# Folding a transformer layer's attention weights at the start of a kernel: transposes and wide low-rank products in place of matmuls against the identity

## What was changed

- The chunks of the query, key and value weights are transposed by TensorE transposes instead of float32 matmuls against the identity, into banks of their own.
- The low-rank terms are computed as products of 512 columns (256 and 256 for keys and values) into other banks. ScalarE copies them, scaled and reordered, to SBUF, and VectorE adds the transposed weight to them.
- The keys' and values' third is handled first, and its high and low parts are made at once; those of the two query thirds are made by VectorE between the first rope products. A projection waits for its own third only.
- The transposes of the low-rank B matrices come ahead of the transposes of x. The key and value weights are loaded ahead of the query weights, and the transfer of the 1 MB matrix `sel` is issued later.
- The output weight leaves the set-up. In periods 1 to 5 of attention batch 0 TensorE computes its low-rank term as two products of 512 columns and transposes the sum in eight pieces, VectorE adds and splits, ScalarE rounds. VectorE's copy of `sel` moves there too.

The diff, without the bookkeeping of SBUF places in front (`wo_raw` now lies over `wo_lo`, `wo_sum` over `o_hi`):

```diff
...
@@ -196,11 +198,10 @@
     small = sb("small", [P, 5, TT])
 
 
-    w_raw, b_raw, wo_raw = over(
+    w_raw, b_raw = over(
         at_probs,
         ("w_raw", [P, OCH, P], F32),
-        ("b_raw", [P, OCH + 1, RANK], F32),
-        ("wo_raw", [P, PAIRS * P], F32))
+        ("b_raw", [P, OCH + 1, RANK], F32))
     w_fold, sel_raw, sel_max_raw = over(
         at_k0 + 16384,
         ("w_fold", [P, 3, 512], F32),
@@ -210,7 +211,8 @@
     lora_b = o_flat[:, 0:(OCH + 1) * P].rearrange("p (o d) -> p o d", o=OCH + 1)
     lora_a = o_flat[:, 1792:1792 + 3 * P].rearrange("p (o d) -> p o d", o=3)
     oa_raw = o_flat[:, 2304:2304 + 1024]
-    wo_fold = o_t[:, 0:2, :]
+    wo_raw, = over(at_wo_lo, ("wo_raw", [P, 2, 512], F32))
+    wo_sum, = over(at_o_hi, ("wo_sum", [P, 2, 512], F32))
 
 
     ps_pair = [ctx.enter_context(nc.psum_tensor(f"ps_pair{i}", [P, 2, 512], F32)) for i in range(2)]
@@ -222,13 +224,23 @@
     ps_hidden = half_bank[0:2]
     ps_weight = half_bank[2:4] + [ps_sum[:]]
     ps_y = [ps_out, ps_post]
+    FOLD_ORDER = (2, 0, 1)
+    turned_bank = {2: half_bank[0], 0: half_bank[1], 1: half_bank[2]}
+    rank_bank = {2: ps_sum[:], 0: ps_out[:], 1: ps_post[:]}
 
 
     ident_loaded = sem("ident_loaded")
     const_loaded = sem("const_loaded")
     b_loaded = sem("b_loaded")
     w_loaded = sem("w_loaded")
+    wq_loaded = sem("wq_loaded")
+    lora_loaded = sem("lora_loaded")
     wo_loaded = sem("wo_loaded")
+    folded = sem("folded")
+    wo_pe = sem("wo_pe")
+    wo_act = sem("wo_act")
+    wo_dve = sem("wo_dve")
+    sel_loaded = sem("sel_loaded")
     set_pe = sem("set_pe")
     set_act = sem("set_act")
     set_dve = sem("set_dve")
@@ -369,6 +381,7 @@
     X_STATS, X_NORM = 13, 14
     INV_HI = 1
     SPREAD = 2
+    WO_RANK, WO_TURN = 1, 3
     O_SPLIT = 5
     O_PROJ = 6
     Y_COPY, Y_NORMED = 14, 15
@@ -447,10 +460,10 @@
         sp.dma_start(b_raw[:, 12, :], oB).then_inc(b_loaded, 16)
         sp.dma_start(cos_sb[:], cos_t).then_inc(const_loaded, 16)
         sp.dma_start(sin_sb[:], sin_t).then_inc(const_loaded, 16)
-        sp.dma_start(sel_raw[:], sel_d).then_inc(const_loaded, 16)
         sp.dma_start(sel_max_raw[:], sel_m_d).then_inc(const_loaded, 16)
         sp.dma_start(one_hot[:], one_hot_d).then_inc(const_loaded, 16)
         sp.dma_start(low_rows[:], low_rows_d).then_inc(const_loaded, 16)
+        sp.dma_start(sel_raw[:], sel_d).then_inc(sel_loaded, 16)
         sp.dma_start(router_sb[:], router_w).then_inc(loaded_small, 16)
         sp.dma_start(router_bias[:], router_b.partition_broadcast(P)).then_inc(loaded_small, 16)
         sp.dma_start(bias_rows[0:EC, :], b1.rearrange("(c e) h -> c (e h)", e=EPC)).then_inc(loaded_small, 16)
@@ -706,6 +719,10 @@
                 last = nc.scalar.activation(ps_post[:, t * P:(t + 1) * P], ps_post[:, t * P:(t + 1) * P], ACT.Identity,
                                             bias=y_shift[:, t:t + 1], scale=rstd[:, 1, t:t + 1])
             last.then_inc(y_normed, 1)
+
+        def round_wo(half):
+            act.wait_ge(wo_pe, half + 3)
+            nc.scalar.activation(wo_hi[:, 4 * half:4 * half + 4, :], ps_post[:].rearrange("p (a d) -> p a d", d=D), ACT.Copy).then_inc(wo_act, 1)
 
         def round_xe(c):
             act.wait_ge(prep_pe2, c.nth(ROUTE_PE, 1))
@@ -768,6 +785,8 @@
                     inverse_hi(b - 1)
                 if b > 0 and O_SPLIT <= r < O_SPLIT + PAIRS:
                     out_hi(b - 1, r - O_SPLIT)
+                if b == 0 and WO_TURN < r <= WO_TURN + 2:
+                    round_wo(r - WO_TURN - 1)
                 if t % 2 == 0 and t > 0:
                     copy_out(t // 2 - 1)
 
@@ -788,35 +807,29 @@
                 if n:
                     exponentials(n)
 
-        for n, a in enumerate((qA, kA, vA)):
-            act.dma_start(lora_a[:, n, :], a).then_inc(w_loaded, 16)
-        act.dma_start(oa_raw, oA).then_inc(w_loaded, 16)
-        act.dma_start(w_raw[:, 0:8, :], Wq.rearrange("(o p) d -> p o d", p=P)).then_inc(w_loaded, 16)
         act.dma_start(w_raw[:, 8:10, :], Wk.rearrange("(o p) d -> p o d", p=P)).then_inc(w_loaded, 16)
         act.dma_start(w_raw[:, 10:12, :], Wv.rearrange("(o p) d -> p o d", p=P)).then_inc(w_loaded, 16)
-        act.dma_start(wo_raw[:], Wo).then_inc(wo_loaded, 16)
+        for n, a in enumerate((qA, kA, vA)):
+            act.dma_start(lora_a[:, n, :], a).then_inc(lora_loaded, 16)
+        act.dma_start(w_raw[:, 0:8, :], Wq.rearrange("(o p) d -> p o d", p=P)).then_inc(wq_loaded, 16)
+        act.dma_start(oa_raw, oA).then_inc(lora_loaded, 16)
+        act.dma_start(wo_raw[:], Wo.rearrange("d (a c) -> d a c", a=2)).then_inc(wo_loaded, 16)
+
+        act.wait_ge(set_pe, 1)
+        for n in FOLD_ORDER:
+            nc.scalar.activation(lora_b[:, 4 * n:4 * n + 4, :], rank_bank[n][0:RANK, :], ACT.Copy, scale=LORA_SCALE)
+        nc.scalar.activation(lora_b[:, 12, :], half_bank[3][0:RANK, 0:P], ACT.Copy, scale=LORA_SCALE).then_inc(set_act, 1)
         x_hi(0)
-
-        act.wait_ge(set_pe, 1)
-        nc.scalar.activation(lora_b[:, 0:4, :], half_bank[0][0:RANK, :], ACT.Copy, scale=LORA_SCALE)
-        nc.scalar.activation(lora_b[:, 4:8, :], half_bank[1][0:RANK, :], ACT.Copy, scale=LORA_SCALE)
-        nc.scalar.activation(lora_b[:, 8:12, :], half_bank[2][0:RANK, :], ACT.Copy, scale=LORA_SCALE)
-        nc.scalar.activation(lora_b[:, 12, :], half_bank[3][0:RANK, 0:P], ACT.Copy, scale=LORA_SCALE).then_inc(set_act, 1)
-
-        for n in range(3):
-            act.wait_ge(set_pe, 2 + n)
+        for k, n in enumerate(FOLD_ORDER):
+            act.wait_ge(set_pe, 5 + k)
             for c0, c1, is_v in ((0, 512, False),) if n < 2 else ((0, 256, False), (256, 512, True)):
-                src, dst = half_bank[n][:, c0:c1], w_fold[:, n, c0:c1]
+                src, dst = rank_bank[n][:, c0:c1], w_fold[:, n, c0:c1]
                 if not is_v:
                     src = src.rearrange("p (h i e) -> p h e i", e=2, i=HALF)
                     dst = dst.rearrange("p (h e i) -> p h e i", e=2, i=HALF)
                 last = nc.scalar.activation(dst, src, ACT.Copy, scale=QK_SCALE if n < 2 else 1.0)
             last.then_inc(set_act, 1)
         for n in range(PROJ):
-            if n == 1:
-                act.wait_ge(set_pe, 5)
-                nc.scalar.activation(wo_fold[:, 0, :], ps_out[:], ACT.Copy)
-                nc.scalar.activation(wo_fold[:, 1, :], ps_post[:], ACT.Copy).then_inc(set_act, 1)
             stack_hi(0, n)
         copy_max(0)
         x_hi(1)
@@ -938,6 +951,22 @@
             dve.wait_ge(y_normed, a + 1)
             dve.wait_ge(x_again_loaded, 16 * (a + 1))
             nc.vector.tensor_tensor(x1, ps_post[:].rearrange("p (t d) -> p t d", t=TT), x_again[:], ALU.add).then_inc(x1_done, 1)
+
+        def prepare_wo(r):
+            if r == WO_RANK:
+                dve.wait_ge(sel_loaded, 16)
+                nc.vector.tensor_copy(sel[:], sel_raw[:])
+            if WO_RANK < r <= WO_RANK + 2:
+                half = r - WO_RANK - 1
+                dve.wait_ge(wo_pe, half + 1)
+                dve.wait_ge(wo_loaded, 16)
+                nc.vector.tensor_tensor(wo_sum[:, half, :], ps_post[:], wo_raw[:, half, :], ALU.add).then_inc(wo_dve, 1)
+            if WO_TURN < r <= WO_TURN + 2:
+                half = r - WO_TURN - 1
+                part = slice(4 * half, 4 * half + 4)
+                dve.wait_ge(wo_act, half + 1)
+                nc.vector.tensor_tensor(wo_lo[:, part, :], ps_post[:].rearrange("p (a d) -> p a d", d=D), wo_hi[:, part, :].bitcast(F32),
+                                        ALU.subtract).then_inc(wo_dve, 1)
 
         def norm_xe(c):
             dve.wait_ge(xe_loaded, c.nth(16, 16))
@@ -1116,6 +1145,8 @@
                     inverse_lo(b - 1)
                 if r == X_STATS and b + 2 < NB:
                     norm_x(Batch(b + 2))
+                if b == 0:
+                    prepare_wo(r)
                 if r == X_NORM and b + 2 < NB:
                     norm_x_out(b + 2)
                 if r == Y_NORMED and b > 0:
@@ -1148,26 +1179,45 @@
         norm_x(Batch(0))
         norm_x_out(0)
         x_lo(0)
-        dve.wait_ge(const_loaded, 6 * 16)
+
+        def fold(n):
+            k = FOLD_ORDER.index(n)
+            dve.wait_ge(set_pe, 2 + k)
+            dve.wait_ge(set_act, 2 + k)
+            for c0, c1, is_v in ((0, 512, False),) if n < 2 else ((0, 256, False), (256, 512, True)):
+                src, dst = turned_bank[n][:, c0:c1], w_fold[:, n, c0:c1]
+                parts = [(src, dst)]
+                if not is_v:
+                    src = src.rearrange("p (h i e) -> p h e i", e=2, i=HALF)
+                    dst = dst.rearrange("p (h e i) -> p h e i", e=2, i=HALF)
+                    parts = [(src[:, :, e, :], dst[:, :, e, :]) for e in range(2)]
+                for src, dst in parts:
+                    last = nc.vector.scalar_tensor_tensor(dst, src, QK_SCALE if n < 2 else 1.0, dst, ALU.mult, ALU.add)
```

(97 more changed lines are left out.)

## What the kernel has to compute

```python
def _lora_proj(x, W, A, Bm):
    return x @ W.T + x @ A.T @ Bm.T * LORA_SCALE      # rank 8

# attention: 16 query heads, 4 key and value heads of width 64
q = _lora_proj(x, Wq, qA, qB)     # Wq (1024, 128)
k = _lora_proj(x, Wk, kA, kB)     # Wk (256, 128)
v = _lora_proj(x, Wv, vA, vB)     # Wv (256, 128)
q, k = rope(q), rope(k)
out = softmax(q k^T / sqrt(64)) v
y = _lora_proj(out, Wo, oA, oB)   # Wo (128, 1024)

x = x + layernorm(attention(layernorm(x)))
x = x + layernorm(experts(layernorm(x)))
```

## Where the time went without the edit

| what | before |
|---|---|
| time, median of 3 runs | 2458.05 us (2455.64 to 2459.09) |
| the profiled execution's own time | 2457.3 us |
| its span | 2455.2 us |
| TensorE matmul busy | 2331.7 us (95%) |
| VectorE busy | 1643.9 us (67%) |
| ScalarE busy | 1287.1 us (52%) |
| GpSimd busy | 1830.9 us (75%) |
| share of TensorE in the chain that ended last | 80% |
| first query, key or value projection starts | 33.53 us |
| first transposed score of batch 0 starts | 89.76 us |

### Its profile

The page is one execution under the profiler, slowest core; times in us unless marked ns, Lnnn a source line. Parts: engine busy times, 40 slices in busy tenths (PEclk is TensorE's granted clock), DMA queues, the critical chain, the costliest instruction groups (busy, mean ns, idle before and its releaser), DMA issues.

```text
span 2455.2 us, 36888 instructions
## 1 busy us (share of the span) xinstructions
PE 2331.7 (95%) x13686; PEld 1402.4 (57%) x13686; DVE 1643.9 (67%) x2755; ACT 1287.1 (52%) x1851; POOL 1830.9 (75%) x1350
## 2 busy tenths in 40 slices
PE   7799999999999999999999999999987899999998
PEld 5445555555555555555555555555445777787776
DVE  3656666665757666665757666665684777787775
ACT  1244444444444444444444444444444777777776
POOL 1477877777787877778787877777675777887787
PEclk9899999999999999999999999999998999999999
DMA  2000000000000000000000000000200000000000
GB/s 59 5 1 9 1 14 14 1 14 1 14 1 14 1 14 11 4 14 1 14 1 14 1 14 3 12 10 1 65 9 22 22 14 27 27 27 14 27 22 22
DMA packets 59422, 34.26 MB, mean 14 GB/s; under 512 B 4022, under 2 KB 58340, under 8 KB 58988
## 3 DMA queue, kind: packets, MB, share of 16 engines
q1 hardware_dynamic: 57452, 30.55, 4.4%
q10 hardware_dynamic: 1792, 1.36, 0.2%
HBM read 23.51 MB, written 8.39 MB: 13 GB/s over the span
## 4 chain that ended last, share of the span: by engine, by line
PE 80%; ACT 10%; DVE 4%; issue 4%; POOL 2%; DMA 0%; DVEq 0%; POOLq 0%; SPq 0%; ACTq 0%
PE ps_out L1307 19%; ACT probs L673 9%; PE ps_pair L1266 6%; PE ps_pair L1289 6%; PE ps_prep L1250 4%; PE ps_pair L1295 4%; PE ps_pair L1291 4%; PE ps_pair L1293 4%; PE ps_pair L1421 3%; PE ps_pair L1423 3%; PE ps_pair L1422 3%; PE ps_sum L1319 3%; PE ps_post L1372 2%; PE ps_prep L1272 2%; PE ps_post L1334 1%
## 5 line engine op out<-in xcount | busy, mean ns | idle before, releaser
L911 DVE TENSOR_REDUCE neg_max<-ps_pair 128x2 f32<-128x1024 f32 x512 | 608.7, 1218 | 258.7 <-PE ps_pair L1266 258.7
L673 ACT ACTIVATE probs<-ps_pair 128x1024 f32<-128x1024 f32 x512 | 501.6, 1026 | 213.0 <-PE ps_pair L1295 210.9
L598 POOL TENSOR_TENSOR gated_lo<-gated,gated_hi 128x512 fp32r<-128x512 f32 x320 | 416.3, 1321 | 113.5 <-ACT gated_hi L736 105.7
L1307 PE MATMUL ps_out<-probs,v_sb 128*64 128x512 f32 x2048 | 496.1, 605 | 0.0
L580 POOL TENSOR_TENSOR probs_sum<-probs_sum,probs 128x1024 f32<-128x1024 f32 x128 | 304.0, 2375 | 192.0 <-ACT probs L673 192.0
L576 POOL TENSOR_TENSOR probs_sum<-probs 128x1024 f32<-128x1024 f32 x128 | 303.9, 2374 | 162.8 <-ACT probs L673 162.8
L583 POOL TENSOR_TENSOR probs_sum<-probs_sum,probs 128x1024 f32<-128x1024 f32 x128 | 302.7, 2365 | 18.9 <-POOL probs_sum L580 0.9
L1266 PE MATMUL ps_pair<-k_pair,q_block 64*128 64x512 f32 x1024 | 221.0, 466 | 38.9 <-ACT probs L673 32.1
L1307 PEld LDWEIGHTS ps_out<-probs,v_sb 128*64 128x64 f32 x2048 | 124.3, 136 | 220.4 <-issue 220.2
L683 ACT ACTIVATE o_t<-ps_out 128x512 f32<-128x512 f32 x128 | 76.4, 597 | 311.1 <-PE ps_out L1307 311.1
L1289 PE MATMUL ps_pair<-q_block,k_pair 64*128 64x512 f32 x1024 | 230.4, 446 | 8.2 <-DVE neg_max L911 8.2
(11 more groups left out here) (210 smaller groups left out, 4710.3 us busy)
## 6 DMA issues: line engine op xcount, KB each, us to landing
x_in<-in_L_attn_x_dram SPq DMA_DIRECT2D x16, 256.0 KB, 3.1
x_again<-in_L_attn_x_dram SPq DMA_DIRECT2D x16, 256.0 KB, 3.6
x_after_attention<-y_t SPq DMA_DIRECT2D x16, 256.0 KB, 2.4
x_in<-x_after_attention SPq DMA_DIRECT2D x16, 256.0 KB, 3.2
xe_again<-x_after_attention SPq DMA_DIRECT2D x16, 256.0 KB, 3.4
out_dram<-out_sb SPq DMA_DIRECT2D x16, 256.0 KB, 2.4
sel_raw<-const_sel_dram SPq DMA_DIRECT2D x1, 1024.0 KB, 7.6
spread_raw<-const_spread_dram SPq DMA_DIRECT2D x1, 1024.0 KB, 7.6
```

The lines of the kernel that those rows point to most:

```text
L598: nc.gpsimd.tensor_tensor(gated_lo[:, g % SPLITS, :], gated[:, g % GATED, :], gated_hi[:, g % SPLITS, :].bitcast(F32), ALU.subtract).then_ ...
L673: nc.scalar.activation(probs[:, s % 4, :, :], ps_pair[s % 2][:], ACT.Exp).then_inc(exp_done, 1)
L911: nc.vector.reduce_max(neg_max[:, group % 2, qt, pair % GP:P:HD], ps_pair[i][:], AX_X, negate=True).then_inc(max_done, 1)
L1307: last = mm(ps_out[HD * j:HD * j + HD, :], v_sb[b % 2][:, kt, kv * HD:(kv + 1) * HD], probs[:, s % 4, j, :], start=(kt == 0), stop=(kt == ...
```

## Forecast, written ahead of the run

The prediction took the set-up to lie wholly on the path, its fold bound by TensorE. Attention about 22 us earlier, some 3 us paid back in batch 0 and 0 to 5 us of low clock made 18 us less: 2440 us, 2433 to 2448.

## On the chip

New time over old: 0.9923, so faster.

The kernel after takes 2439.19 us in the median of 4 runs (2436.26 to 2440.90), against 2456.85 us (2455.54 to 2459.09) for the kernel before in the same comparison. The ratio is 0.9923, with a 95% interval of 0.9910 to 0.9937. That is 17.7 us less. The span of the profiled execution went from 2455.2 to 2439.1 us.

What follows compares the result with a forecast made beforehand.

Steps and rivals of the forecast that it cites:

- The set-up lies on the path, and the attention starts about 22 us earlier: Set-up: no attention runs before it; first projection near 20 us, first rope transposes about 25 us, attention about 22 us earlier.
- The saving comes from replacing matmuls against the identity by transposes: Set-up fold, bound by TensorE: 12 transposes taking 3.1 us replace identity matmuls; first projection starts 13 us earlier.
- Moving the output weight takes about 11 us out of the set-up: End of the set-up: the output weight's eight chunks, holding TensorE some 11 us up to 47.7, go away.
- Batch 0 pays back some 3 us for the added work, with room on VectorE: Attention batch 0, TensorE 96% busy: two products (1.9 us) and eight transposes (about 1.3 us) cost some 3 us.
- 0 to 5 us of low clock in the projections: Projections: a sparser set-up may keep TensorE's clock low through more of them, costing 0 to 5 us.
- The strongest way to slower, half clock through the first 45 us of TensorE in batch 0: Batch 0: gaps from new handshakes keep the clock low, adding about 45 us, near 2483 us; slower given 0.02.

Runs made afterwards that it cites:

- the old products grouped: Kernel before with its fold products reordered, all identity products ahead of the rank-8 ones, output weight likewise and still in the set-up; 2441.42 us, 0.9937 of before.
- the new fold of the query, key and value weights alone: Kernel after with the output weight folded in the set-up as in the kernel before; 2443.92 us, 0.9945 of the kernel before.
- the old products spaced: Kernel before with each chunk's rank-8 product placed after the next chunk's identity product, so kinds still alternate; 2455.26 us, 0.9990 of the kernel before.

## Looking back

### Why the prediction was right, and where its reason was wrong

**The main cause.** The old fold was slow because it alternated between a product of 128 rows (chunk times identity) and one of 8 rows (the low-rank term), and did so at the lower of the clock's two levels (1.2 GHz, half of 2.4). The profile of the kernel before has no record of the clock there; its products ran at the 0.72 us that the same products took, with the output weight alone moved, at a granted clock of 0.50. The change does the two kinds in separate blocks. With the kernel before changed only in the order of those products, all identity products ahead of all low-rank ones, the median fell to 2441.42 us from 2458.64: 17.2 us, against 17.7 for the whole change. Its 48 fold instructions took 5.8 us in place of 17.4. With the two kinds still alternating, but never twice in a row into the same columns, the time was 2455.26 us and a product still took 0.72 us. So neither the transposes, nor the wide products, nor the moved output weight are needed for most of the gain.

**How much is the change of kind and how much the clock.** An instruction of the old fold took 0.36 us at half clock and 0.21 us at the full clock when alternating (0.72 and 0.42 us for two, in the kernel before with the output weight alone moved). In a block it took 0.12 us at the full clock and about 0.21 us at half clock (eight identity instructions from 24.97 to 26.67 us, with the old products grouped). As an estimate from these, 48 instructions cost 17.4 us alternating at half clock, 10.1 alternating at the full clock, 10.2 grouped at half clock and 5.8 grouped at the full clock. The two halves of the cost are about equal, and grouping removed both. That the clock follows from the order rests on one profile each: in two runs with alternating products the fold began at a granted clock of 1.00, which fell to 0.50 at 15.3 us; with the products grouped it began at 1.00 and stayed there until 20.0 us, when the fold was done.

**The set-up lies on the path, and the attention starts about 22 us earlier: right.** It started 23.9 us earlier. The first projection was expected near 20 us and came at 20.33; the first rope transposes were expected at 25 us and came at 25.16. That it came out so closely is luck, for the terms under it were off and cancelled. The B transposes started at 10.69 us, not 8.4. From there to the end of the weight transposes it took 5.6 us, not 7.0, and the keys' and values' low-rank product 1.1 us, not 1.7, since TensorE came to the full clock during them (granted 1.00 from 15.4 to 18.8 us). In a run with the same set-up whose B matrices landed earlier, the first projection came at 18.94 us.

**The saving comes from replacing matmuls against the identity by transposes: wrong.** This is the step that failed. With the transposes put back to identity matmuls the kernel took 2440.10 us, against 2439.19. 24 identity instructions in a row took 2.84 us at the full clock, and 12 transposes 1.47 us at that clock (with the new fold of the query, key and value weights alone), so the transposes are worth about 1.4 us. The prediction took the 0.36 us that an instruction took in the kernel before for the price of an identity instruction. It was the price of an instruction next to one of another kind, at half clock.

**Moving the output weight takes about 11 us out of the set-up: right for the old fold only.** Moved alone, it brought forward the start of the attention by 13.7 us, and cut the time by only 5.4 us (2452.46 against 2457.82). Its chunks cost 11.4 us because they alternated too. Grouped, they took 4.7 us in the set-up, about what the move costs in batch 0.

**Batch 0 pays back some 3 us for the added work, with room on VectorE: too small.** Of the lead, 6.1 us went back. Without TensorE's share of the output weight only 1.7 us did, so that share cost 4.4 us. The rows show 2.1 us of products and 1.1 us of transposes, the 3 us that were forecast, and waits of 0.28 and 0.78 us for VectorE, which the prediction left out. The remaining 1.7 us go with the clock: in the kernel after TensorE was at half clock for 7.4 us of the first 11 us of the attention (the granted clock is 0.66 from 65.9 to 76.8 us); in the kernel before its granted clock reads 0.78 over the first 6.6 us, which is 2.9 us at half clock. Of the runs without TensorE's work for the output weight in batch 0, the one that leaves this work out and the one with the old products grouped have the low clock too (0.67 and 0.66 over the first 11 us) and gave back 1.7 and 1.9 us. The one with the new fold of the query, key and value weights alone, which has the copy of `sel` in batch 0 as well, and the one with the old products spaced read 0.89 and 0.90, gave back 0.3 us and gained 0.4. So the size of this rest follows the clock, and VectorE's own passes were nearly free, as said: 1.7 us went back with them and 1.9 without. The prediction had placed 0 to 5 us of low clock in the projections instead, of which its sum counts 1, and there the rows reach the higher pace at the fourth of twelve in both kernels.

**The strongest way to slower, half clock through the first 45 us of TensorE in batch 0: did not come.** (45 us on 2440 would be 2485 us, not the 2483 stated.) The granted clock is 1.00 from 76.8 us on in the kernel after.

**In sum,** the set-up gave 2 us more than forecast and batch 0 took back some 2 us more, so that 18 us were forecast and 17.7 measured. That the two errors cancelled is luck. The path and the time were right, the reason for the gain was wrong.

### What to carry to other kernels

Where small TensorE products run slower than their size explains, look at what stands next to them: alternating 128-row and 8-row products cost three times as much here as the same products in two blocks, about half of it by the clock. Before rewriting a fold, try its instructions in another order; here that alone brought 17.2 us, against 17.7 for the rewrite. And work moved out of an exposed set-up onto an engine that is 96% busy is paid again, with its waits: 4.4 us here.

### What the runs showed of the hardware

- A change between a 128-row and an 8-row product leaves a gap of 0.22 us before the next weight load at half clock. The gap is most of what a product of two instructions costs more than in a block (0.72 against 0.43 us). The Trainium skill, page "TensorEngine Tiling (Array Packing)", section "Key Properties", says that a change of the tiling mode, not merely of the tile, drains TensorE. The rows agree with such a cost at each change of kind; whether an 8-row product counts as another mode is not shown by a run here.
- A busy TensorE is no warrant of a full clock. In the alternating fold (15.4 to 32 us, with the output weight alone moved) it was busy 15.18 of 16.60 us and had 0.50 of the clock (1.2 GHz); in the same products grouped it was busy 5.78 of 5.80 us and had 1.00 (2.4 GHz).
- A stretch that lies ahead of a profile's first record of the clock shows 1.00, whatever the clock was. In the kernel before that record begins at 51.7 us. It shows 1.00 from 14 to 33.5 us, yet its products took the 0.72 us that the kernel with the output weight alone moved took at a recorded 0.50. There the pace of the rows tells the clock.
- The B matrices, loaded in the same order in four runs, let TensorE start at 8.63, 8.76, 9.15 and 10.69 us. Leads of different profiles can be compared to about 2 us, not closer, where the set-up begins with that load.
